# A graph attention pass: the maxima go to DRAM, and the values are summed first, in the bank in which the logits are then finished

## Chip, cores and metric

One core of one Trainium2 chip runs the whole program. The metric is device time in microseconds (us) of one execution. Engines are named as the profile names them: PE is TensorE, PEld its weight loads, DVE VectorE, ACT ScalarE, POOL GpSimd, SP SyncE; SPq and ACTq are DMA issues from those queues.

## Reference

Four graph layers in a row on 12500 nodes of 64 features and 212500 edges sorted by destination. The change concerns the last one:

```python
x = hood_coords
d = gelu(layer_norm(x @ Wd1 + bd1, g1, b1))
d = gelu(layer_norm(d @ Wd2 + bd2, g2, b2))
w1, w2, w3 = features @ W1, features @ W2, features @ W3
logits = w1[target] - w2[source] + d
seg_max = segment_max(logits, target)
e = exp(logits - seg_max[target])
denom = segment_sum(e, target)
out = segment_sum(e / denom[target] * (w3[source] + d), target)
```

## The kernel before

Earlier passes build each layer's sums; during four of them the edge features d are computed and stored in DRAM (edge_d), feature by edge. The last pass, number 7, is the attention. It works on 208 groups of 8 chunks of 128 edges (GROUP = 8, GROUPS = 208), one turn of a loop holding two groups. Of the 8 chunks of a group (k = 2j + s) the four with s = 0 lie on partitions 0 to 63 and those with s = 1 on partitions 64 to 127 of a 128 x 512 tile, so that one instruction treats 1024 edges. Buffers come in two halves, h = c % 2 for group c.

Each engine has its own program, written out by hand, and keeps its own order; semaphores tie them together.

- SP, attention_loads(c, h): eight loads of rows of w1 (w1_win), then edge_d (dt_in), the destinations (dst_ab) and the masks. The next but one group's loads start when values_ready says that the group's buffers are free.
- GpSimd: eight gathers (L648) of 128 table rows a group, 128 wide: columns 0 to 63 hold -w2 of the source, 64 to 127 hold w3. They wait for ScalarE's copy of the indices (idx_ready).
- TensorE, for group c in this order: values(c) puts d and the eight value products into the PSUM bank value; turn_back(c-1) transposes the running sums; logits(c+1) puts d (L1808), the eight gathered products (L1814) and, after turn_maxima(c-1), the eight products of w1 with one-hot columns (L1825) into the bank logit[h]. Between these pieces, at eight places called between(), stand the eight collected chunks of group c-2 (collect: L1799, and for s = 1 a one-column product into star, L1795).
- VectorE, attention_group: a scan for the running maximum (L1467), add(0), L1471, add(1), the subtractions L1474 (shift_ready) and L1475 (excess_ready), a copy, add(2), one-hot tiles and more adds, then two scans with a product between them: L1490, L1493 (probability times value), L1499. add(k) adds the collected chunk k of group c-2 to the sums (L1151) and waits for its matmul.
- ScalarE, for group c: after values_ready the indices of the next turn (L924); sums_back(c-1), two copies out of PSUM (L910, L912); after shift_ready and excess_ready the two exponentials (L928, L930); maxima_back(c-1) (L916).

The maxima of the running scan are needed for one node only, which lies on the border between the two halves of the edges: star_sel picks its last edge, and the one-column products L1795 collect its maximum in PSUM over the whole pass.

TensorE's order in one group, as the loop writes it:

```python
values(c, h, between)
if not at_start(c):
    turn_back(c - 1, 1 - h, between)
logits(c + 1, t + h, 1 - h, between, lambda: turn_maxima(c - 1, 1 - h))
```

Of the kernel before, what the change touches and what calls it, by code (L numbers as in the profile page):

```python
# [17 lines left out]
D = 64  # L18
# [133 lines left out]
def build(nc, a):  # L152
# [3 lines left out]
    with ctx:  # L156
# [3 lines left out]
        def sem(name):  # L160
            return ctx.enter_context(nc.semaphore(name))
# [8 lines left out]
        mask_d = dram("mask_d", [2, HALF])  # L170
        x_d = dram("x_d", [NP, D])
# [33 lines left out]
        centred = sb("centred", [P, 2])  # L205
        small = sb("small", [P, 16])
# [54 lines left out]
        m_rows = [sflat[:, 1024 + 256 * x:1280 + 256 * x].rearrange("p (j w) -> p j w", j=4) for x in range(2)]  # L261
# [46 lines left out]
        value = psum[:, 2, :]  # L308
        o_back, s_back, m_back = psum[:, 3, :], psum[:, 4, :], psum[:, 3, :]
        star = psum[0:D, 7, 0:1]  # L310
# [80 lines left out]
        o_copied = sem("o_copied")  # L391
        m_turned = sem("m_turned")
        rows_ready = sem("rows_ready")
        pw_ready = sem("pw_ready")
        next_loaded = sem("next_loaded")
# [30 lines left out]
        def _(sp):  # L426
# [156 lines left out]

            def attention_loads(c, h):
# [24 lines left out]


# [101 lines left out]
        def _(act):  # L712
# [191 lines left out]
            def sums_back(c, x):  # L904

                act.wait_ge(turned_back, c + 1)
                if not (isinstance(c, int) and c < 2):

                    act.wait_ge(summed, PASS0(7) + (c - 1) * GROUP)
                act.copy(os_rows[x][:, :, :, 0:64], o_back.rearrange("p (j s w) -> p j s w", j=4, s=2))\  # L910
                    .then_inc(o_copied, 1)
                act.copy(os_rows[x][:, :, :, 64:128], s_back.rearrange("p (j s w) -> p j s w", j=4, s=2))  # L912
# [6 lines left out]
            for t in turns(act, TURNS):  # L919
                for h in range(2):  # L920
                    c = 2 * t + h

                    act.wait_ge(values_ready, c + 1)
                    act.copy(idx[:, 8 * h:8 * h + 8], src_i[:, bass.ds((t + 1) * K + 8 * h, 8)]).then_inc(idx_ready, 1)  # L924
                    if not at_start(c):
                        sums_back(c - 1, 1 - h)
                    act.wait_ge(shift_ready, c + 1)
                    act.activation(rr, rr, ACT.Exp).then_inc(factor_ready, 1)  # L928
                    act.wait_ge(excess_ready, c + 1)
                    act.activation(pp, pp, ACT.Exp).then_inc(p_ready, 1)  # L930
                    if not at_start(c):
                        maxima_back(c - 1, 1 - h)
            sums_back(GROUPS - 1, 1)
            maxima_back(GROUPS - 1, 1)
# [8 lines left out]
        def _(dve):  # L943
# [3 lines left out]
            def set_up():  # L947
# [22 lines left out]
                link(dve.tensor_scalar(l3_w[:, 0:64], l3_w[:, 0:64], -1.0, None, ALU.mult))  # L970
                link(dve.tensor_scalar(l0_minus[:, 0, :], l0_b[:], -1.0, None, ALU.mult))
# [429 lines left out]
            for h in range(2):  # L1401
# [13 lines left out]
            own.step(dve.tensor_scalar(star_sel, dst_i[:].rearrange("p (c s) -> p c s", s=2)[:, :, 1], border, None,  # L1415
                                       ALU.is_equal))
            own.wait()
            link(dve.tensor_tensor(star_sel, star_sel, weight[:].rearrange("p (c s) -> p c s", s=2)[:, :, 1], ALU.mult))
# [7 lines left out]
            dve.wait_ge(star_ready, 1)  # L1426

# [19 lines left out]
            def attention_group(t, h):  # L1447
# [14 lines left out]
                if not (isinstance(c, int) and c < 2):  # L1462

                    dve.wait_ge(m_turned, c - 1)
# [27 lines left out]
                dve.wait_ge(values_ready, c + 1)  # L1492
                dve.tensor_tensor(pw, pp, value, ALU.mult).then_inc(pw_ready, 1)  # L1493
# [25 lines left out]
            dve.wait_ge(fix_pe, 1)  # L1519
# [5 lines left out]
            link(dve.tensor_copy(fix[0:D, 1:2], star))  # L1525
# [10 lines left out]
            dve.wait_ge(fix_pe, 2)  # L1536
# [10 lines left out]
        def _(pe):  # L1547
# [238 lines left out]
            pe.matmul(star, zeros_b[:, 0:64], zeros_b[:, 0:1], start=True, stop=False)  # L1786

            def collect(c, x, k):
# [5 lines left out]
                if s == 1:  # L1794
                    pe.matmul(star, m_rows[x][:, j, :], star_sel[:, bass.ds(c * 4 + j, 1)], start=False, stop=False)  # L1795
# [6 lines left out]
            def logits(c, t, h, between, halfway=None):  # L1802
# [15 lines left out]
                if halfway:  # L1818
                    halfway()
# [26 lines left out]
            def turn_maxima(c, h):  # L1846

                pe.wait_ge(o_copied, c + 1)
                settle(pe)
                for j in range(4):  # L1850
                    last = pe.transpose(m_back[:, j * P:(j + 1) * P], mm[:, h, 1 + j * P:1 + (j + 1) * P], ident[:])
                last.then_inc(m_turned, 1)

            def values(c, h, between):

                between()
                if not at_start(c):

                    pe.wait_ge(pw_ready, c)
                pe.matmul(value, ident[:], dt_in[:, h, :], start=True, stop=False, skip_group_check=True)  # L1860
                for k in range(GROUP):
                    j, s = k // 2, k % 2
                    last = pe.matmul(value[s * D:(s + 1) * D, j * P:(j + 1) * P], gathered[:, h * GROUP + k, 64:128],  # L1863
                                     ident[:], start=False, stop=k == GROUP - 1, skip_group_check=True)
                    if k == GROUP // 2 - 1:
                        between()
                last.then_inc(values_ready, 1)

            logits(0, 0, 0, lambda: None)
            for t in turns(pe, TURNS, tail=1):  # L1870
                for h in range(2):
# [12 lines left out]
                    if not (isinstance(c, int) and c == GROUPS - 1):  # L1884
                        logits(c + 1, t + h, 1 - h, between,
                               None if at_start(c) else lambda: turn_maxima(c - 1, 1 - h))
                    else:
                        turn_maxima(c - 1, 1 - h)
# [5 lines left out]
            turn_maxima(GROUPS - 1, 1)  # L1894
            for k in range(GROUP):
                collect(GROUPS - 1, 1, k)
            pe.matmul(star, zeros_b[:, 0:64], zeros_b[:, 0:1], start=False, stop=True).then_inc(fix_pe, 1)

# [56 lines left out]
```

## Time and profile before

| | |
|---|---|
| runs, median of 3 | 17769.1 us (17767.83 to 17775.12) |
| the profiled execution's own time | 17785.84 us |
| its span | 17783.8 us |
| mean granted clock of TensorE | 0.876 |
| PE busy over the span | 12877.7 us, 72% |
| DVE busy | 10567.0 us, 59% |
| ACT busy | 3337.9 us, 19% |
| POOL busy | 11395.4 us, 64% |
| attention pass | about 15176 to 17705 us |

The shares are means over the span; the attention pass has its own. A busy time is the union of an engine's instructions, without register and semaphore instructions. The idle time ahead of an instruction is put down to what released it.

### The profile page before, as it was taken

To read this page: it belongs to the slowest core of one execution; us is meant where nothing else is said; L and a number is where in the kernel's file an instruction comes from. 1 tells how busy PE (TensorE), PEld (TensorE's weight loads), DVE (VectorE), ACT (ScalarE), POOL (GpSimd) and SP (SyncE) were. 2 spreads that over 40 slices of the span, in tenths; PEclk is the share of its full clock that TensorE was granted. 3 is DMA by queue.
4 is the path that set the end of the run, shared out by engine and by line. 5 is a ranking of instruction groups with operands and counts; after the bars stand their busy time and mean duration, and the time that the engine had idled before them with its cause. 6 is when DMAs were issued, how large, how long until landed. Compare 5 with 4: busy or idle time off the path is not lost.

```text
span 17783.8 us, 289327 instructions
## 1 busy us (share of the span) xinstructions
PE 12877.7 (72%) x54826; PEld 7133.5 (40%) x54826; DVE 10567.0 (59%) x32727; ACT 3337.9 (19%) x5926; POOL 11395.4 (64%) x11204
## 2 busy tenths in 40 slices
PE   5665333348887887777777778777656556999998
PEld 3332222223334333444454445333322223777776
DVE  6665333345555556655555555555555555788888
ACT  0000000010001000333323332333233332122222
POOL 5776666656665666455555555555567775777776
PEclk9999999999987997888888887988766665999999
DMA  7711111126654665555555555555411111555665
GB/s 307 286 26 17 9 9 9 9 66 178 178 167 130 179 178 136 167 183 183 184 164 185 181 184 146 157 156 155 119 37 33 33 33 41 147 153 153 153 153 123
DMA packets 1508275, 2269.36 MB, mean 128 GB/s; under 512 B 728651, under 2 KB 932811, under 8 KB 1488940
## 3 DMA queue, kind: packets, MB, share of 16 engines
q1 hardware_dynamic: 1065744, 1740.76, 30.6%
q0 software_dynamic: 417280, 476.00, 14.3%
q10 hardware_dynamic: 24348, 42.84, 0.7%
q8 instruction: 289, 4.73, 0.1%
q14 instruction: 614, 5.03, 0.1%
HBM read 1926.62 MB, written 331.85 MB: 127 GB/s over the span
## 4 chain that ended last, share of the span: by engine, by line
PE 60%; DVE 18%; issue 12%; DVEq 5%; DMA 3%; ACT 2%; POOL 0%; SPq 0%; POOLq 0%; ACTq 0%
PE psum L1644 19%; PE psum L1628 16%; DVE wide L1227 8%; PE psum L1799 4%; DVE ring L1141 3%; DVEq L1154 3%; PE psum L1700 3%; PE psum L1707 3%; PE psum L1825 3%; PE psum L1703 2%; PE psum L1814 2%; DVE agg L1151 2%; DMA a_d<-wide 1%; PE psum L1588 1%; PE psum L1863 1%
## 5 line engine op out<-in xcount | busy, mean ns | idle before, releaser
L648 POOL DMA_INDIRECT ring<-table,idx x10592 | 10485.7, 990 | 5330.7 <-issue 3093.2
L1628 PE MATMUL psum<-ring 128*64 128x128 f32 (+1 forms) x17856 | 4324.8, 355 | 4431.5 <-DVE ring L1141 2631.5
L1151 DVE TENSOR_TENSOR agg<-psum,agg 64x128 f32 (+1 forms) x10592 | 3004.8, 284 | 4503.1 <-PE psum L1628 4072.1
L1628 PEld LDWEIGHTS psum<-ring 128*64 128x64 f32 (+1 forms) x17856 | 2601.5, 186 | 6932.1 <-issue 4952.1
L1644 PE MATMUL psum<-xn_flat,stage 128*64 128x512 f32 (+3 forms) x8820 | 4412.8, 630 | 6.9 <-DMA xn_flat<-a_d 6.9
L1141 DVE TENSOR_SCALAR ring<-iota,dst_l,weight 128x128 f32<-128x128 f32 x7264 | 2513.2, 352 | 722.0 <-issue 720.0
L719 ACT COPY idx<-src_i 128x4 int32 (+1 forms) x2232 | 430.6, 193 | 10027.1 <-PE psum L1628 9985.2
L1644 PEld LDWEIGHTS psum<-xn_flat,stage 128*64 128x64 f32 (+1 forms) x8820 | 1418.0, 183 | 1495.2 <-issue 1453.1
L1227 DVE RECIPROCAL wide<-wide 128x512 f32<-128x512 f32 x416 | 1391.3, 3344 | 45.4 <-ACT wide L795 41.2
L673 POOL DMA_INDIRECT a_d<-wide x544 | 857.7, 1577 | 541.7 <-DMA a_d<-wide 510.1
L1306 DVE TENSOR_SCALAR wide<-psum,wide 128x128 f32<-128x128 f32 x544 | 190.9, 351 | 1258.1 <-PE psum L1724 1258.1
L1274 DVE TENSOR_SCALAR stage<-iota_b,hist_f 128x128 bf16<-128x128 bf16 x3344 | 846.8, 253 | 4.0 <-issue 2.3
L1275 DVE TENSOR_SCALAR hist_hi<-iota_b,hist_f 128x98 bf16<-128x98 bf16 x3344 | 847.0, 253 | 0.3
L1707 PE MATMUL psum<-hist_hi,stage 128*128 128x98 bf16 x3344 | 816.1, 244 | 1.4 <-DVE hist_hi L1275 0.5
L1707 PEld LDWEIGHTS psum<-hist_hi,stage 128*128 128x128 bf16 x3344 | 334.9, 100 | 890.6 <-issue 611.4
L801 ACT ACT_TABLE_LOAD x416 | 533.7, 1283 | 238.2 <-DVE wide L1229 232.0
L1700 PE MATMUL psum<-wide,mlp 6*128 6x512 f32 (+1 forms) x832 | 574.5, 777 | 1.7 <-ACT wide L801 0.8
L1141 DVE TENSOR_SCALAR ring<-iota,dst_l 128x128 f32<-128x128 f32 x1664 | 476.2, 295 | 145.9 <-issue 145.9
L1703 PE MATMUL psum<-wide,blk 128*128 128x512 f32 x832 | 536.5, 731 | 22.9 <-ACT wide L791 19.6
L795 ACT ACT_TABLE_LOAD x415 | 532.4, 1283 | 7.9 <-issue 0.5
L791 ACT ACTIVATE wide<-psum,centred 128x512 f32<-128x512 f32 x416 | 285.8, 687 | 1151.2 <-PE psum L1700 1149.2
L1825 PE MATMUL psum<-wide 128*64 128x128 f32 x3328 | 494.6, 282 | 0.0
(249 smaller groups left out, 11923.0 us busy)
## 6 DMA issues: line engine op xcount, KB each, us to landing
xn_flat<-a_d SPq DMA_DIRECT2D x1960, 512.0 KB
a_d<-wide SPq DMA_DIRECT2D x9, 25088.0 KB
ring<-table,idx POOLq DMA_INDIRECT x10592
wide<-in_dst_rows SPq DMA_DIRECT2D x208, 512.0 KB
stage<-table SPq DMA_DIRECT2D x490, 128.0 KB
wide<-w_table SPq DMA_DIRECT2D x1664, 32.0 KB
wide<-edge_d SPq DMA_DIRECT2D x208, 256.0 KB
wide<-mask_d SPq DMA_DIRECT2D x416, 128.0 KB
```

What stands on the lines that cost most here:

```text
L648: pool.indirect_dma_start(gathered[:, k, 0:PASS_WIDTH[q]], None, table, bass.IndirectOffsetOnAxis(ap=idx[:, k:k + 1], axis=0))\
L673: pool.indirect_dma_start(cells, bass.IndirectOffsetOnAxis(ap=sc_idx[x][:, k:k + 1], axis=0), sc_val[x][:, k:k + 1], None, compute_op=ALU. ...
L1141: dve.tensor_scalar(onehot[:, k % 4, :], iota[:], dst_l[:, bass.ds(col, 1)], scale, ALU.is_equal, ALU.mult).then_inc(onehot_ready, 1)
L1151: dve.tensor_tensor(to, (window3[k % 2] if q == 7 else window[k % 4])[0:w], to, ALU.add).then_inc(added, 1)
L1227: own.step(dve.reciprocal(e_sd, e_sd))
L1275: dve.tensor_scalar(hist_hi[:, k % HIST_RING, :], iota_b[:, 0:BLOCKS], hist_f[:, 1, k:k + 1], None, ALU.is_equal).then_inc(hist_ready, 1)
L1628: pe.matmul(window[k % 4][0:w], gathered[:, k, 0:w], onehot[:, k % 4, :], start=True, stop=True)\
L1644: last = pe.matmul(dense[x][0:w, 0:cols], t_ring(job % SLOTS, w)[:, j, :], a_ring[:, e % SLOTS, j, 0:cols], start=job == 0 and j == 0, sto ...
L1700: pe.matmul(e_prod, w, x, start=True, stop=True).then_inc(e_mm, 1)
L1703: pe.matmul(e_var, blk[:], e_sq, start=True, stop=True).then_inc(e_mm, 1)
L1707: pe.matmul(hist, hist_lo[:, k % HIST_RING, :], hist_hi[:, k % HIST_RING, :], start=False, stop=False)\
L1825: last = pe.matmul(to, w1_win[:, h * GROUP + k, :], spread[:, 4 * s + j, :], start=False, stop=k == GROUP - 1, skip_group_check=True)
```

## The change

Four things are changed together. The values are no longer summed in a bank of their own: start_logits(c+1) puts d and the value products into logit[h], ScalarE copies the bank to SBUF (keep_values, semaphore values_kept), and finish_logits(c+1) adds to the same bank the gathered products, whose table columns now hold -w2 - w3, and the w1 products. VectorE's product takes the values from SBUF. The transposes of the maxima, their copy and the star products go; ScalarE issues one DMA a group that stores the maxima in DRAM (m_d), and at the end SP loads one column of it, whose place (star_at) is counted during the set-up of the pass. SP's loads wait for that count (star_known), and then for logits_ready in place of values_ready. ScalarE's order changes: indices after logits_ready, then the exponentials, the store, keep_values(c+1), sums_back(c-1).

```diff
+        values_s = [xn_flat[:, BLOCKS * D:BLOCKS * D + GCOLS], sflat[:, GROUP * P:GROUP * P + GCOLS]]
...
+            sp.wait_ge(star_known, 1)
...
-                    sp.wait_ge(values_ready, c - 1)
+                    sp.wait_ge(logits_ready, c - 1)
...
+            for h in range(2):
+                sp.wait_ge(m_stored[h], 16 * TURNS)
+            sp.dma_start(star[:], m_d[D:P, bass.ds(at, 1)], allow_slow_non_contiguous=True).then_inc(star_loaded, 16)
...
-            def maxima_back(c, x):
-                act.wait_ge(m_turned, c + 1)
-                act.copy(m_rows[x], m_back.rearrange("p (j s w) -> p j s w", j=4, s=2)[:, :, 1, :])\
...
+            def keep_values(c, x):
+                act.wait_ge(values_ready, c + 1)
+                if not (isinstance(c, int) and c < 2):
+                    act.wait_ge(pw_ready, c - 1)
+                act.copy(values_s[x], logit[x]).then_inc(values_kept, 1)
...
-                    act.wait_ge(values_ready, c + 1)
+                    act.wait_ge(logits_ready, c + 1)
                     act.copy(idx[:, 8 * h:8 * h + 8], src_i[:, bass.ds((t + 1) * K + 8 * h, 8)]).then_inc(idx_ready, 1)
-                    if not at_start(c):
-                        sums_back(c - 1, 1 - h)
                     act.wait_ge(shift_ready, c + 1)
                     act.activation(rr, rr, ACT.Exp).then_inc(factor_ready, 1)
                     act.wait_ge(excess_ready, c + 1)
                     act.activation(pp, pp, ACT.Exp).then_inc(p_ready, 1)
+                    act.dma_start(m_d[:, bass.ds(c * GCOLS, GCOLS)], mm[:, h, 1:GCOLS + 1]).then_inc(m_stored[h], 16)
+                    if not (isinstance(c, int) and c == GROUPS - 1):
+                        keep_values(c + 1, 1 - h)
                     if not at_start(c):
-                        maxima_back(c - 1, 1 - h)
+                        sums_back(c - 1, 1 - h)
...
+                link(dve.tensor_tensor(l3_w[:, 0:64], l3_w[:, 0:64], l3_w[:, 64:128], ALU.subtract))
...
-                dve.wait_ge(values_ready, c + 1)
-                dve.tensor_tensor(pw, pp, value, ALU.mult).then_inc(pw_ready, 1)
+                dve.wait_ge(values_kept, c + 1)
+                dve.tensor_tensor(pw, pp, values_s[h], ALU.mult).then_inc(pw_ready, 1)
...
-                if s == 1:
-                    pe.matmul(star, m_rows[x][:, j, :], star_sel[:, bass.ds(c * 4 + j, 1)], start=False, stop=False)
...
-            def logits(c, t, h, between, halfway=None):
+            def start_logits(c, t, h, between):
 
                 pe.wait_ge(in3[h], 16 * IN3 * (t + 1))
...
                         pe.wait_ge(gathered_s[h * GROUP + k], 16 * (TURN0(7) + t + 1))
+                        last = pe.matmul(to, gathered[:, h * GROUP + k, 64:128], ident[:], start=False,
+                                         stop=k == GROUP - 1, skip_group_check=True)
+                        if k == GROUP - 1:
+                            last.then_inc(values_ready, 1)
+                        if j == 3:
+                            between()
+
+            def finish_logits(c, t, h, between):
+
+                pe.wait_ge(values_kept, c + 1)
+                for s in range(2):
+                    for j in range(4):
+                        k = 2 * j + s
+                        to = logit[h][s * D:(s + 1) * D, j * P:(j + 1) * P]
                         pe.matmul(to, gathered[:, h * GROUP + k, 0:64], ident[:], start=False, stop=False,
                                   skip_group_check=True)
                         if j == 3:
                             between()
...
-                pe.matmul(value, ident[:], dt_in[:, h, :], start=True, stop=False, skip_group_check=True)
-                for k in range(GROUP):
-                    j, s = k // 2, k % 2
-                    last = pe.matmul(value[s * D:(s + 1) * D, j * P:(j + 1) * P], gathered[:, h * GROUP + k, 64:128],
-                                     ident[:], start=False, stop=k == GROUP - 1, skip_group_check=True)
...
-                    values(c, h, between)
+                    last = isinstance(c, int) and c == GROUPS - 1
+                    if not last:
+                        start_logits(c + 1, t + h, 1 - h, between)
                     if not at_start(c):
                         turn_back(c - 1, 1 - h, between)
...
+                    if not last:
+                        finish_logits(c + 1, t + h, 1 - h, between)
```

## Rows read from the trace of the kernel before

**Rows 1.** Windows: TensorE, its weight loads, VectorE, ScalarE, GpSimd busy; granted clock; DMA.
```profile
...
2400.00:3600.00 1200.00, 402.82 (x2068) 282.53 (x2068) 435.84 (x1922) 14.29 (x74) 756.39 (x591) 1.00 0.16 8
5000.00:6000.00 1000.00, 820.44 (x3069) 385.01 (x3067) 577.76 (x2529) 87.72 (x214) 640.11 (x675) 0.83 0.54 153
15300.00:17500.00 2200.00, 2200.00 (x16074) 1608.87 (x16074) 1896.32 (x3655) 492.07 (x1097) 1750.70 (x1463) 1.00 0.60 152
...
```
**Rows 2.** Chain of waits from 15500 to 17300 us, by line.
```profile
...
by line: PE psum L1799 26.2%; PE psum L1825 18.1%; PE psum L1814 16.5%; PE psum L1863 9.7%; PE psum L1808 7.1%; PE psum L1860 7.1%; PE psum L1839 4.8%; PE psum L1851 3.6%; PE psum L1842 3.6%; PE psum L1795 3.2%
...
```
**Rows 3.** Groups from 15300 to 17500 us: busy us, mean ns; idle before, releasers.
```profile
...
L648 POOL DMA_INDIRECT ring<-table,idx x1463 | 1752.3, 1198 | 449.6 <-issue 421.6 <-ACT idx L924 28.0
...
```
**Rows 4.** Timeline of one attention group: start us, us, engine, line, operation.
```profile
...
16508.49 0.68 DVE L1474 TENSOR_TENSOR wide<-wide 128x512 f32<-128x512 f32 x1
...
16508.66 0.65 PE L1839 MATMUL psum<-ident,wide 128*128 128x128 f32 x4
...
16508.91 4.09 SPq L592 DMA_DIRECT2D wide<-w_table  x8
...
16509.08 0.68 DVE L1475 TENSOR_TENSOR wide<-psum,wide 128x512 f32<-128x512 f32 x1
...
16509.22 0.94 POOL L648 DMA_INDIRECT ring<-table,idx  x1 [0.30 <-ACT idx L924]
...
16510.10 0.58 ACT L910 COPY stage<-psum 128x512 f32<-128x512 f32 x1 [1.04 <-PE psum L1842]
...
16510.44 1.02 PE L1808 MATMUL psum<-wide,ident 128*128 128x512 f32 x2
...
16511.06 0.64 ACT L928 ACTIVATE wide<-wide 128x512 f32<-128x512 f32 x1
...
16511.39 1.09 PE L1814 MATMUL psum<-ident,ring 128*64 128x128 f32 x8
...
16511.59 0.63 ACT L930 ACTIVATE wide<-wide 128x512 f32<-128x512 f32 x1
...
16512.41 0.49 PE L1799 MATMUL psum<-wide 128*128 128x128 f32 x2
...
16512.83 0.76 PE L1814 MATMUL psum<-ident,ring 128*64 128x128 f32 x5
...
16513.25 1.27 DVE L1490 TENSOR_TENSOR_SCAN wide<-wide 128x512 f32<-128x512 f32 x1
...
16513.35 1.93 POOL L648 DMA_INDIRECT ring<-table,idx  x1 [0.30 <-issue]
...
16513.84 0.49 PE L1799 MATMUL psum<-wide 128*128 128x128 f32 x2
...
16514.30 1.19 SPq L601 DMA_DIRECT2D wide<-mask_d  x2
16514.47 0.29 DVE L1151 TENSOR_TENSOR agg<-psum,agg 128x128 f32 x1
...
16514.70 0.65 PE L1825 MATMUL psum<-wide 128*64 128x128 f32 x4
...
16515.28 0.49 PE L1799 MATMUL psum<-wide 128*128 128x128 f32 x2
...
16519.06 0.66 PE L1863 MATMUL psum<-ident,ring 128*64 128x128 f32 x8
...
16520.70 0.33 PE L1839 MATMUL psum<-ident,wide 128*128 128x128 f32 x1
...
```
**Rows 5.** Timeline in an earlier pass: ScalarE's DMA issue beside its own instruction.
```profile
...
9412.41 0.69 ACT L791 ACTIVATE wide<-psum,centred 128x512 f32<-128x512 f32 x1 [2.17 <-PE psum L1700]
9412.56 0.29 ACTq L831 DMA_DIRECT2D wide<-in_edge_attr  x1
...
```
**Rows 6.** Timeline at the start of the attention pass.
```profile
...
15176.33 3.99 SPq L592 DMA_DIRECT2D wide<-w_table  x8
...
15190.53 0.06 DVE L1425 MEMSET wide<- 128x1 f32 x1
...
```

More of the change, by code:

```diff
@@ L170, in build @@
         mask_d = dram("mask_d", [2, HALF])
+        m_d = dram("m_d", [P, HALF])
         x_d = dram("x_d", [NP, D])
@@ L205, in build @@
         centred = sb("centred", [P, 2])
+        star = sb("star", [D, 1])
+        star_at = sb("star_at", [1, 1], I32)
         small = sb("small", [P, 16])
@@ L307, in build @@
         logit = [psum[:, 0, :], psum[:, 1, :]]
-        value = psum[:, 2, :]
-        o_back, s_back, m_back = psum[:, 3, :], psum[:, 4, :], psum[:, 3, :]
-        star = psum[0:D, 7, 0:1]
+        values_s = [xn_flat[:, BLOCKS * D:BLOCKS * D + GCOLS], sflat[:, GROUP * P:GROUP * P + GCOLS]]
+        o_back, s_back = psum[:, 3, :], psum[:, 4, :]
+        star_count = psum[0:1, 7, 0:1]
         dense = [psum[:, 2 + x, :] for x in range(2)]
@@ L390, in build @@
         turned_back = sem("turned_back")
-        o_copied = sem("o_copied")
-        m_turned = sem("m_turned")
+        m_stored = [sem("m_stored0"), sem("m_stored1")]
+        star_counted = sem("star_counted")
+        star_known = sem("star_known")
+        star_loaded = sem("star_loaded")
         rows_ready = sem("rows_ready")
         pw_ready = sem("pw_ready")
+        values_kept = sem("values_kept")
         next_loaded = sem("next_loaded")
@@ L608, in _ @@
                     attention_loads(c, h)
+            at = nc.values_load_multi_w_load_instructions(
+                star_at[0:1, 0:1], engines=[mybir.EngineType.SP], min_val=0, max_val=HALF - 1,
+                skip_runtime_bounds_check_because="an edge of the second half")[1][0]
+            for h in range(2):
+                sp.wait_ge(m_stored[h], 16 * TURNS)
+            sp.dma_start(star[:], m_d[D:P, bass.ds(at, 1)], allow_slow_non_contiguous=True).then_inc(star_loaded, 16)
             rows = a["out"][0:(STEPS - 1) * SC, :].rearrange("(i b p) d -> i p b d", b=SB, p=P)
@@ L1414, in _ @@
             own.wait()
[L1415 to L1418, printed above, removed]
+            count = small[:, 6:7]
+            link(dve.tensor_scalar(star_sel, dst_i[:].rearrange("p (c s) -> p c s", s=2)[:, :, 1], border, None,
+                                   ALU.is_equal))
+            link(dve.tensor_reduce(count, star_sel, AX.X, ALU.add))
+            dve.memset(small[:, 7:8], 1.0).then_inc(star_counted, 1)
             link(dve.scalar_tensor_tensor(pd, dst_i[:], iota_p[:], dst_l[:], ALU.add, ALU.subtract))
@@ L1426, in _ @@
             dve.wait_ge(star_ready, 1)
+            dve.wait_ge(star_counted, 2)
+            dve.tensor_scalar(star_at[:], star_count, -1.0, None, ALU.add).then_inc(star_known, 1)
             def spread_out(c, h, t, s):
@@ L1785, in _ @@
             pe.wait_ge(star_ready, 1)
-            pe.matmul(star, zeros_b[:, 0:64], zeros_b[:, 0:1], start=True, stop=False)
+            pe.wait_ge(star_counted, 1)
+            pe.matmul(star_count, small[:, 6:7], small[:, 7:8], start=True, stop=True).then_inc(star_counted, 1)
             def collect(c, x, k):
@@ L1844, in turn_back @@
                 between()
[L1846 to L1859, printed above, removed]
-                pe.matmul(value, ident[:], dt_in[:, h, :], start=True, stop=False, skip_group_check=True)
-                for k in range(GROUP):
-                    j, s = k // 2, k % 2
-                    last = pe.matmul(value[s * D:(s + 1) * D, j * P:(j + 1) * P], gathered[:, h * GROUP + k, 64:128],
-                                     ident[:], start=False, stop=k == GROUP - 1, skip_group_check=True)
[L1865 to L1869, printed above, removed]
+            start_logits(0, 0, 0, lambda: None)
+            finish_logits(0, 0, 0, lambda: None)
             for t in turns(pe, TURNS, tail=1):
```

27 lines of the change are left out of this document (8 added, 19 removed).

## The prediction

> **What bounds the kernel now.** I read the page first, then its stages by windows, then the chain of waits, the groups and the timeline of the attention pass, which is the only stage that the change touches inside a loop. That pass is the 208 groups of 1024 edges near the end of the span. In 2200 us of it TensorE is busy for 2200 us at a granted clock of 1.00, VectorE for 1896, GpSimd for 1751 [rows 1]. The chain of waits through it is TensorE alone: its ten lines there add up to 99.9% [rows 2]. One group takes 12.04 us: its transposes L1839 start at 16508.66 and the next group's at 16520.70 [rows 4]. So 208 groups are 2506 us, and 0.1 us in a group is 21 us in the end.
>
> The reader is to see two more things. GpSimd is nearly as full as TensorE: a gather takes 1198 ns, and 422 us "issue" over 1463 gathers is 0.29 us between two, so eight take 8 x (1.20 + 0.29) = 11.9 us; its only true wait is 28.0 us over 183 groups, 0.15 us each [rows 3]. And the gathers are stretched by VectorE: the one that starts at 16509.22, under a VectorE instruction that reads PSUM and SBUF, takes 0.94 us; the one at 16513.35, 0.1 us after the start of a scan with both inputs in SBUF, takes 1.93 [rows 4]. Eight at 0.94 would be 8 x 1.23 = 9.9 us, so 2.0 us of each group are such stretching.
>
> **What the change takes from TensorE.** Its chain has L1860, the second copy of the edge features into PSUM (7.1%), L1851, the transposes of the maxima (3.6%), and L1795, the star products (3.2%) [rows 2]: 13.9% of 12.04 us is 1.67 us.
>
> What is given back is in the order of the value matmuls. Today L1863 alternates between the outputs on partitions 0 to 63 and 64 to 127 (k = 0, 1, 2 ...), and four of them (x8 instructions) take 0.66 us. In the new start_logits they run with s outside, as L1814 does, whose four take 1.02 us from 16511.39 to 16512.41 [rows 4]. L1863's whole share of the chain is 9.7%, 1.17 us for eight [rows 2], against 2.03 for eight in L1814's way: 0.9 us more. The net is 12.04 - 1.67 + 0.86 = 11.23 us.
>
> The same from the spacing of starts, which I need for the order [rows 4]: the 512-column product L1808 0.95 us (16510.44 to 16511.39); four L1814 1.02, or 1.01 for the second four (16512.83 to 16513.84); one collected chunk L1799 0.42 (to 16512.83); turn_back from L1839 to L1808, with its two chunks, 1.78, of which one star product goes, a quarter of the 3.2% [rows 2] or 0.1, so 1.68; two L1825 0.58 (16514.70 to 16515.28); four L1825, of L1814's shape, 1.02. The new group is: start_logits 0.95 + 1.02 + 0.42 + 1.01 + 0.42 = 3.82; turn_back 1.68; finish_logits 1.02 + 0.42 + 1.01 + 0.42 + 0.58 + 0.42 + 0.58 + 0.42 + 1.02 = 5.89. Together 11.39 us. Between the two, TensorE's work is 11.3 us, only 0.7 less than now. Were it never to wait, the gain would be 0.7 x 208 = 150 us.
>
> **What the change puts on the path.** finish_logits(c+1) waits for ScalarE's copy of the values (values_kept). On ScalarE's queue that copy stands behind both exponentials of group c and the store of the maxima. Those wait for VectorE's subtractions L1474 and L1475, and VectorE does add(0) before L1471 and add(1) before L1474. Each add needs one collected chunk. Today chunk 0 is the first thing in values(); now it comes after the 512-column product and four matmuls, and chunk 1 after four more. So the chain, from the start of L1808 at t = 0 [rows 4]: chunk 1 starts at 0.95 + 1.02 + 0.42 + 1.01 = 3.40. VectorE's add L1151 starts 0.63 after its chunk (16513.84 to 16514.47) and takes 0.29: 4.32. L1474 from there, L1475 0.60 later (16508.49 to 16509.08) for 0.68: 5.60. A hand-over is 0.14 (the chunk's 0.49 ends at 16514.33, the add starts at 16514.47): the second exponential starts at 5.74, the next ScalarE instruction 0.53 later (16511.06 to 16511.59): 6.27. The copy is like L910, 0.58: 6.85, and with a hand-over TensorE starts finish_logits at 6.99. It was ready at 3.82 + 1.68 = 5.50. Stall 1.5 us, and the period is 6.99 + 5.89 = 12.88 us. One of the pieces on this chain (the 1.01) still holds a star product's 0.1 us, so I take 12.8.
>
> The store of the maxima: the trace has no such store in this pass. A ScalarE-issued DMA takes 0.29 us of issue and runs beside an ACTIVATE that started 0.15 us before it [rows 5], so it lies under the exponential: 0 from below. From above it stands in line with its 0.3 to 0.4: 13.2. I take 0, the row being the nearest. Its 256 KB a group are 21 GB/s beside 152, at a DMA share of 0.60 [rows 1]; bandwidth is not out. But the row loads, issued right after the logits now, are issued to the end 6.6 us after their first (16508.91 to 16514.30 + 1.19) [rows 4], so at t = 6.8, and must be there at 12.8. Today they have 7.0 us to the next L1808 at 16522.48, one period after 16510.44, and TensorE never waits. So they cost nothing, or at most 1.0 us a group were all 7.0 used; I take nothing, as no row shows a wait for them here.
>
> On GpSimd the indices of group c+2 are now released after logits(c), not after values(c), which ends about 3 us later in TensorE's order (two chunks, L1860 and L1863 lie between): its 0.15 us of waiting goes. VectorE's L1493 becomes a product of two SBUF operands and can stretch a gather as the scan did: below 0, above its own 0.68 us (as L1475), so 11.9 to 12.6 us a group. I take 0.2, since most instructions of this length catch no gather at its start: hidden under 12.8. The Trainium skill (SBUF — State Buffer, Who interferes with whom) has it that a VectorE instruction with two SBUF inputs contends with a GpSimd instruction that reads SBUF; by that rule L1493 joins the others, and GpSimd would be nearest to a bound of its own, the second rival below; the trace's 1.93 against 0.94 us agrees with it.
>
> Outside the loop: SP's first loads start at 15176.33, and VectorE's set-up ends at 15190.6 [rows 6]. Now SP waits for that end, so the first group waits for loads that come after it: 6.6 us of issue and some 2 of landing (an estimate), +9 us, once; at least 6.6, at most 6.6 + 7.0, the landing of above. The new count, its matmul and the fetch of one column are single instructions under 2 us; the end I set at 0.
>
> **Sum.** (12.8 - 12.04) x 208 = 158, + 9 = 167 us, on the profiled run's 17785.8 us (span 17783.8 and 2 around it), whose own time is 16.7 over the median 17769.1 of the runs. On the median: 17936; I say 17930.
>
> **The rivals.** *Faster:* the copy is there before TensorE wants it, because VectorE gets through its subtractions without waiting on chunks 0 and 1. For it speaks that the two exponentials need only 1.2 us. The period is 11.3 plus the stall, so a stall under 0.7 decides the sign. GpSimd then stands at 11.9 with today's stretching: 17769 - 29 + 9 = 17749; only if its gathers miss the scans can it go to 11.3 and 17620. Against it speaks that both adds stand ahead of the subtractions in program order.
> *GpSimd becomes the bound:* VectorE's locked instructions fall on more gathers, 12.6 (17894) and, with a chain that passes over the late gathers into the copy, up to 13.3 (18040). The late row loads give the like.
> *No change:* the stall is just what TensorE saves: 17740 to 17800.
> *The clock:* TensorE now stands still 1.5 us in each 12.8, 88% busy. In 5000:6000, at 82% busy, the granted clock is 0.83; in 2400:3600, at 34%, it is 1.00 [rows 1]. So the share alone does not decide, and short stops need not cost it. At 0.83 the 3.40 and 5.89 us of the chain become 11.2, the period 14.7: 18330. The Trainium skill (TensorE: Matmul & The Clock Gate, Part 1) states that the clock follows how busy the engine has been lately; the first of these two rows agrees, the second shows no loss.
>
> **How the numbers follow.** The copy on the chain, 12.5 to 13.1 us a group, 17870 to 18000: 0.60. GpSimd or the row loads as bound, to 18080: 0.12. No change: 0.08. Faster: 0.15. Clock: 0.05. The range leaves out the faster case and the clock, 0.20: 17740 to 18080. Slower by over 0.2% (36 us, about what this kernel's timing can tell): 0.77; within: 0.08; faster: 0.15.
>
> **What would show it.** Value matmuls in fours of about 1.0 us; TensorE idle about 1.5 us in a group, ended by ScalarE's copy, right before the gathered logits; VectorE's first two adds waiting on L1799 by over 1 us in total more than now; the clock at 1.00; gathers near 1.2 us. I am wrong if TensorE never waits for the copy (then faster), if the wait ahead of its 512-column product is for row loads, or if the clock falls.

## The result, and the profile after

The change makes the kernel slower by 1.5%: 18029.2 us (18017.3 to 18051.1) against 17769.6, ratio 1.0147 [1.0129, 1.0165], 260 us. The profiled execution took 18024.57 us (span 18022.8), 239 us over that of before. The forecast was 17930, its range ended at 18080. Lines have moved in the new file: L1808 is now L1827, L1863 is L1833, L1814 is L1847, L1825 is L1856, L1799 is L1818, the adds L1151 are L1168, L1474 and L1475 are L1494 and L1495, L1490 and L1493 are L1510 and L1513, the gathers L648 are L662.

First the windows: the same long stretch as in [rows 1], and then two single groups beside each other. Columns as there.

```profile
...
15300.00:17500.00 2200.00, 1900.95 (x12314) 1429.64 (x12312) 1744.63 (x3332) 499.36 (x1001) 1464.63 (x1333) 0.98 0.58 159
...
15346.68:15359.52 12.84, 11.21 (x75) 8.45 (x74) 10.52 (x21) 2.99 (x6) 8.74 (x8) 1.00 0.61 164
15359.52:15373.89 14.37, 12.74 (x76) 9.57 (x75) 10.47 (x21) 2.99 (x6) 8.75 (x8) 0.88 0.52 149
...
```

TensorE was never idle here before; now it stands still for 299 of 2200 us. The undisturbed group takes 12.84 us, of which TensorE works 11.21. The one behind it takes 14.37 with the same instructions and the same 1.63 us of idle time: its granted clock is 0.88, which is the lower of the clock's two levels (1.2 GHz) for part of the group. The clock record has 21 such stretches between 15300 and 17500 us and had none there before; each begins 8.5 to 8.7 us after its group's L1827, behind the stop for the copy, which ends at 6.95. Of 165 groups between two starts of L1827 the mean is 13.22 us, against 12.04.

The timeline of one group, to be read against [rows 4]:

```profile
...
16503.31 3.96 SPq L599 DMA_DIRECT2D wide<-w_table  x8
...
16503.36 1.12 PE L1827 MATMUL psum<-wide,ident 128*128 128x512 f32 x2 [0.23 <-DMA wide<-mask_d]
16504.27 0.94 POOL L662 DMA_INDIRECT ring<-table,idx  x1 [1.97 <-ACT idx L940]
...
16504.41 1.09 PE L1833 MATMUL psum<-ident,ring 128*64 128x128 f32 x8
...
16506.87 0.49 PE L1818 MATMUL psum<-ring,stage 128*128 128x128 f32 x2
...
16507.49 0.29 DVE L1168 TENSOR_TENSOR agg<-psum,agg 128x128 f32 x1 [0.46 <-PE psum L1818]
...
16507.70 0.68 DVE L1494 TENSOR_TENSOR wide<-wide 128x512 f32<-128x512 f32 x1
...
16508.30 0.68 DVE L1495 TENSOR_TENSOR wide<-psum,wide 128x512 f32<-128x512 f32 x1
...
16509.01 0.63 ACT L944 ACTIVATE wide<-wide 128x512 f32<-128x512 f32 x1
16509.08 1.18 SPq L608 DMA_DIRECT2D wide<-mask_d  x2
16509.15 0.36 ACTq L945 DMA_DIRECT2D m_d<-wide  x1
...
16509.67 0.59 ACT L932 COPY stage<-psum 128x512 f32<-128x512 f32 x1
...
16510.31 1.09 PE L1847 MATMUL psum<-ident,ring 128*64 128x128 f32 x8 [1.63 <-ACT stage L932]
...
16512.16 1.27 DVE L1510 TENSOR_TENSOR_SCAN wide<-wide 128x512 f32<-128x512 f32 x1
16512.36 1.83 POOL L662 DMA_INDIRECT ring<-table,idx  x1 [0.30 <-issue]
...
16515.18 1.09 PE L1856 MATMUL psum<-wide 128*64 128x128 f32 x8
...
16517.26 1.12 PE L1827 MATMUL psum<-wide,ident 128*128 128x512 f32 x2 [0.99 <-DMA wide<-mask_d]
...
```

With L1827 at t = 0, the second collected chunk starts at 3.51, VectorE's second add at 4.13, the second exponential at 5.65, the store at 5.79, the copy of the values at 6.31, and the gathered logits at 6.95 after a stop of 1.63 us. The next L1827 is late by another 0.99, for the last row loads. The waits say how often either happens, from 15300 to 17500 us (us in total, times, longest):

```profile
...
POOL ring L662 <- ACT idx L940: 374.0, 165, 3.5
...
PE psum L1847 <- ACT stage L932: 137.3, 84, 1.6
PE psum L1847 <- ACT xn_flat L932: 135.2, 83, 1.6
...
PE psum L1827 <- DMA wide<-mask_d: 25.1, 49, 1.3
...
```

The stop for the copy is in every group (84 + 83 times, one for each half), 272.5 us or 1.63 a group. The loads are late 49 times, 25.1 us or 0.15 a group on average. GpSimd waits 2.2 us a group for its indices (374.0 over 166 groups), and its row, against [rows 3], shows shorter gathers with more idle time:

```profile
...
L662 POOL DMA_INDIRECT ring<-table,idx x1333 | 1465.1, 1099 | 735.4 <-ACT idx L940 374.0 <-issue 361.4
...
```

The chain of waits from 15500 to 17300 us, which was TensorE alone in [rows 2], now passes through the loads and VectorE. Its shares are time on the way of the chain, not time to be won: the loads have 19.8% of it, while TensorE stood still for them for 25.1 us, 1.1%.

```profile
...
by line: DMA wide<-mask_d 19.8%; PE psum L1833 14.3%; PE psum L1818 14.2%; PE psum L1856 10.7%; PE psum L1847 10.5%; PE psum L1827 7.7%; issue 5.8%; DVE wide L1494 4.6%; ACT wide L942 2.9%; SPq L608 1.8%; ACTq L945 1.8%; ACT stage L932 1.4%
...
```

At the start of the pass, beside [rows 6]:

```profile
...
15175.16 3.99 SPq L599 DMA_DIRECT2D wide<-w_table  x8
...
15180.15 1.22 SPq L608 DMA_DIRECT2D wide<-mask_d  x2
...
15186.12 2.07 PE L1827 MATMUL psum<-wide,ident 128*128 128x512 f32 x2 [12.26 <-DMA wide<-mask_d]
...
```

VectorE's set-up ends at 15173.4, and the first product waits 12.3 us for loads that start after it. Before, the two were 0.3 us apart (15190.6 and 15190.85).

### The profile page after: what moved, and what is told of

Same layout as the page of the kernel before. It is cut to its first block, busy times and chain, and to the rows that moved or that the text cites. A ratio compares the mean times of both kernels' runs of the same rounds, so it can differ in the third digit from the quotient of the medians.

```text
span 18022.8 us, 283610 instructions
## 1 busy us (share of the span) xinstructions
PE 12736.8 (71%) x51914; PEld 7083.6 (39%) x51914; DVE 10594.9 (59%) x32730; ACT 3400.9 (19%) x5926; POOL 11238.4 (62%) x11204
## 4 chain that ended last, share of the span: by engine, by line
PE 54%; DVE 18%; issue 13%; DMA 6%; DVEq 5%; ACT 2%; SPq 1%; ACTq 0%; POOL 0%; POOLq 0%
PE psum L1664 19%; PE psum L1648 16%; DVE wide L1244 8%; DVEq L1171 3%; DVE ring L1158 3%; DMA wide<-mask_d 3%; PE psum L1720 3%; PE psum L1727 3%; PE psum L1723 2%; PE psum L1833 2%; PE psum L1818 2%; PE psum L1856 2%; PE psum L1847 2%; DVE agg L1168 2%; DMA a_d<-wide 1%
## 5 line engine op out<-in xcount | busy, mean ns | idle before, releaser
L662 POOL DMA_INDIRECT ring<-table,idx x10592 | 10328.6, 975 | 5733.1 <-issue 3052.8
L1168 DVE TENSOR_TENSOR agg<-psum,agg 64x128 f32 (+1 forms) x10592 | 3010.0, 284 | 4716.8 <-PE psum L1648 4058.3
L1847 PE MATMUL psum<-ident,ring 128*64 128x128 f32 x3328 | 468.8, 286 | 337.5 <-ACT stage L932 170.6
L1847 PEld LDWEIGHTS psum<-ident,ring 128*64 128x64 f32 x3328 | 365.0, 140 | 402.1 <-ACT stage L932 190.4
```

Source lines behind the costliest of these rows:

```text
L662: pool.indirect_dma_start(gathered[:, k, 0:PASS_WIDTH[q]], None, table, bass.IndirectOffsetOnAxis(ap=idx[:, k:k + 1], axis=0))\
L1168: dve.tensor_tensor(to, (window3[k % 2] if q == 7 else window[k % 4])[0:w], to, ALU.add).then_inc(added, 1)
```

## Experiments

Each ratio is against the kernel before on the same chip, where its median lay between 17769.6 and 17798.5 us; the kernel after stands at 1.0147. A ratio is known to about 0.0017 either way, 30 us, and kernels that ran on different chips are compared by their ratios.

**The two parts apart.** *The maxima alone:* the kernel before with the store, the count and the fetched column, but without the transposes of the maxima, their copy and the star products; values() and logits() stay as they were.

> The kernel before with the maxima's part of the change alone: stored to DRAM, no transposes, copies and star products for them; values and logits as before, value matmuls alternating. TensorE's group falls from 12.04 by 0.5 + 0.6 to 10.9 us. Theory 3 (GpSimd needs 11.9 us a group for eight gathers stretched by VectorE and holds the pass then): 11.9, so -30 us, and +12 us for the later start of the first loads: 17750. Rival (the stretching adapts, TensorE or VectorE stays the bound): 10.9 to 11.4 us, 17550 to 17650.

Measured 17595.8 us, ratio 0.9898 [0.9882, 0.9915]: 185 us faster. Its windows and GpSimd's row:

```profile
...
15300.00:17500.00 2200.00, 2193.97 (x14974) 1534.72 (x14972) 2039.59 (x3944) 456.97 (x987) 1696.63 (x1568) 1.00 0.70 187
...
```

```profile
...
L662 POOL DMA_INDIRECT ring<-table,idx x1568 | 1697.6, 1083 | 488.4 <-issue 449.3 <-ACT idx L933 39.1
...
```

TensorE stays full, and the median group, from one start of its 512-column product to the next, takes 11.09 us. GpSimd did not hold it at 11.9: the gathers' mean fell from 1198 to 1083 ns. Fewer of them are stretched: 452 of 1462 gathers took over 1.3 us before, 192 of 1567 do here, though VectorE does the same work in each group. This part alone is faster than the kernel before; the values part, in the form that it has in the change, turns that into a loss. The two ratios are 2.5% apart, some 440 us.

*The order of the value matmuls alone*, in the kernel before:

```diff
-                for k in range(GROUP):
-                    j, s = k // 2, k % 2
+                for n in range(GROUP):
+                    s, j = n // 4, n % 4
+                    k = 2 * j + s
```

> The kernel before with nothing changed but the order of its eight value matmuls: four on partitions 0 to 63, then four on 64 to 127. Theory 1's term for the order: +0.9 us a group on a TensorE that never waits, 12.9 us, 17955 us. Rival (order costs nothing): 17770.

Measured 17961.4, ratio 1.0101 [1.0084, 1.0118], with no wait anywhere. Its TensorE, from the timeline:

```profile
...
16499.90 1.02 PE L1808 MATMUL psum<-wide,ident 128*128 128x512 f32 x2
...
16508.52 1.09 PE L1864 MATMUL psum<-ident,ring 128*64 128x128 f32 x8
...
16512.81 1.02 PE L1808 MATMUL psum<-wide,ident 128*128 128x512 f32 x2
...
```

The group takes 12.91 us, 0.87 more than 12.04, and 0.87 x 208 = 181 us is what the runs show. So the order alone costs as much as L1860's removal gives (7.1% of 12.04, 0.86).

*The alternating order in the kernel after:*

```diff
-                for s in range(2):
-                    for j in range(4):
+                for j in range(4):
+                    for s in range(2):
                         k = 2 * j + s
...
-                        if j == 3:
+                        if k % 4 == 3:
                             between()
```

> The kernel after, with the value matmuls in the order of before (the two halves of the partitions in turn), chunks still behind the fourth and the eighth. Theory 1: the eight take 1.1 to 1.2 us in place of 2.0, chunk 1 and all behind it come 0.9 us earlier, the stall stays 1.6 us: the group goes from 13.2 to about 12.3, 17840 us. Rival (the order of the halves costs nothing, since TensorE waits anyway): the stall grows by what the matmuls save, time within 40 us of 18029.

Measured 17895.6, ratio 1.0067 [1.0050, 1.0084]. Waits of TensorE from 15300 to 17500 us, as above:

```profile
...
PE psum L1847 <- ACT xn_flat L932: 143.1, 88, 1.7
PE psum L1847 <- ACT stage L932: 142.3, 87, 1.7
PE psum L1827 <- DMA wide<-mask_d: 46.3, 82, 1.4
...
```

Undisturbed groups fall from 12.84 to 11.98 us, the 0.86 again (TensorE, one group):

```profile
...
15562.26 1.12 PE L1827 MATMUL psum<-wide,ident 128*128 128x512 f32 x2
...
15574.24 1.13 PE L1827 MATMUL psum<-wide,ident 128*128 128x512 f32 x2
...
```

The stop stays, as all that stands ahead of the copy moves with the matmuls. The low stretches of the clock (25 here) move with it: they begin 7.6 to 7.9 us after L1827 in place of 8.5 to 8.7. The mean group, 12.52 us, gains less: the loads are late more often.

**The row loads.** *A small store* (16 columns a group in place of 512; the border node's correction then reads a column that is stored):

```diff
-act.dma_start(m_d[:, bass.ds(c * GCOLS, GCOLS)], mm[:, h, 1:GCOLS + 1])
+act.dma_start(m_d[:, bass.ds(c * GCOLS, 16)], mm[:, h, 1:17])
```

> The kernel after, storing 16 columns of the maxima a group in place of 512 (8 KB in place of 256 KB, the same instruction); the correction of the one border node then reads a stored column that isn't its own. If the store's traffic slows the row loads: the wait ahead of the 512-column product goes, about 17955 us. If their late issue does (theory 2): within 30 us of 18029. In both the stall ahead of L1847 stays 1.6 us.

Measured 18019.6, ratio 1.0131 [1.0114, 1.0148], which is not apart from the kernel after. But its profile is: first its windows, then TensorE's wait for loads.

```profile
...
15300.00:17500.00 2200.00, 1926.01 (x12361) 1450.82 (x12361) 1750.98 (x3341) 499.57 (x1002) 1460.43 (x1337) 0.97 0.55 140
...
```

```profile
...
PE psum L1827 <- DMA wide<-mask_d: 1.3, 3, 0.6
...
```

The waits for loads are all but gone (25.1 to 1.3 us), so without the store's traffic the loads land in time, late as they are issued. The clock record has 35 low stretches in place of 21, and the time is as before.

*The destinations' load ahead of SP's wait for shift_ready:*

```diff
-                    sp.wait_ge(shift_ready, c - 1)
                 sp.dma_start(dst_ab[:, h], ...)
+                if not (isinstance(c, int) and c < 2):
+                    sp.wait_ge(shift_ready, c - 1)
```

> The kernel after, with SP's load of the destinations ahead of its wait for VectorE's L1494; only the two mask loads stay behind it. Theory 2 (the waits ahead of the 512-column product, 0.35 us a group, come from row loads that are issued after L1494, which the change has made late): the loads land some 0.5 us or more earlier, that wait goes and the group falls to 12.85: about 17955 us; the stall ahead of L1847 stays 1.6 us. Rival (landing is slow for the traffic of the maxima store, not for late issue): no change, within 30 us of 18029.

Measured 17999.2, ratio 1.0118 [1.0101, 1.0135]. TensorE's waits for loads are down to 1.9 us here too. So the store's traffic and the late issue make the loads late together: taking away either is enough. With 26 low stretches the mean group falls from 13.22 to 13.08 us, 29 us in all; the time agrees with that but can't show it, as the two intervals overlap.

*The edge features on a semaphore of their own* (dt3), loaded first, as soon as values_ready says that the group's values are summed; start_logits waits for them alone, and finish_logits for the other eleven loads ahead of L1856:

```diff
+                sp.dma_start(dt_in[:, h, :], edge_d[:, ...]).then_inc(dt3[h], 16)
...
             def start_logits(c, t, h, between):
-                pe.wait_ge(in3[h], 16 * IN3 * (t + 1))
+                pe.wait_ge(dt3[h], 16 * (t + 1))
```

> The kernel after, with the edge features of a group loaded first and on a semaphore of their own; start_logits waits for them alone, the other eleven loads are waited for ahead of the w1 products. Theory 2 sharpened: start_logits asks for all twelve loads one group after logits_ready releases them, 6.6 us of issue and about 6 of landing, and this is the 0.35 us of waiting ahead of the 512-column product. Then that wait goes, the 1.6 us stall for the copy stays: 12.85 us a group, about 17955. Rival (the wait only takes up time that the copy would take): within 30 us of 18029.

Measured 18021.8, ratio 1.0135 [1.0118, 1.0152]: next to nothing. Its windows are the long stretch and two neighbouring groups; the waits are those of TensorE.

```profile
...
15300.00:17500.00 2200.00, 1927.39 (x12371) 1451.14 (x12370) 1751.67 (x3342) 499.59 (x1002) 1463.02 (x1338) 0.97 0.60 159
15343.37:15356.20 12.83, 11.20 (x75) 8.45 (x74) 10.43 (x21) 2.99 (x6) 8.74 (x8) 1.00 0.54 165
15356.20:15370.57 14.37, 12.74 (x75) 9.56 (x75) 10.56 (x21) 2.99 (x6) 8.74 (x8) 0.88 0.60 149
...
```

```profile
...
PE psum L1849 <- ACT stage L934: 137.2, 84, 1.6
PE psum L1849 <- ACT xn_flat L934: 135.2, 83, 1.6
PE psum L1835 <- DMA ring<-table,idx: 0.2, 1, 0.2
...
```

No load is waited for, the stop for the copy is unchanged, and still the mean group takes 13.16 us. The median is 12.84; 34 groups take 14.4, one for each low stretch: 34 x 1.53 / 166 = 0.31. Here, as with the small store, the clock takes back most of what the earlier loads give: its cost rises from 0.19 us a group (21 x 1.53 / 166) to 0.31, where the loads had cost 0.15. Why there are more low stretches in these two profiles is not shown.

**The clock.** This became the open question: is it the stop that lowers it? The last kernel is the one just above with five dummy products into an unused bank ahead of the wait for the copy:

```diff
             def finish_logits(c, t, h, between):
+                if not (isinstance(c, int) and c < 2):
+                    for k in range(5):
+                        pe.matmul(psum[0:D, 2, 0:P], gathered[:, h * GROUP + k, 64:128], ident[:], start=True, stop=True)
                 pe.wait_ge(values_kept, c + 1)
```

> The kernel after the change, with the edge features on a semaphore of their own (so no wait for row loads), and with five dummy products of a gathered tile into an unused PSUM bank in front of the wait for ScalarE's copy, so that TensorE works through most of its stop of 1.63 us. Five take about 0.55 to 0.65 us on the grouped form's spacing of 0.11 to 0.13 us. In the same kernel without them 34 stretches at the lower clock level lie between 15300 and 17500 us, each makes one group 14.37 instead of 12.84 us, and the mean period is 13.16. Theory A, the stops bring the lower clock, and shorter stops bring it less often: fewer groups of 14.4 us, at best none, mean period 12.84 to 13.0, ratio 1.010 to 1.012 against 1.0135. Theory B, the lower clock does not hang on the stops: as many groups of 14.4, mean period 13.16, ratio 1.0135. Theory C, the products are in the way (they outlast the stop): period above 13.16.

Measured 17968.7, ratio 1.0101 [1.0084, 1.0118]. Windows, and one group's stop:

```profile
...
15300.00:17500.00 2200.00, 2131.65 (x14385) 1629.00 (x14384) 1792.98 (x3425) 513.05 (x1029) 1499.21 (x1371) 1.00 0.62 163
...
```

```profile
...
16500.22 1.13 PE L1829 MATMUL psum<-wide,ident 128*128 128x512 f32 x2
...
16505.47 1.31 PE L1846 MATMUL psum<-ident,ring 128*64 128x128 f32 x10
...
16507.16 1.09 PE L1853 MATMUL psum<-ident,ring 128*64 128x128 f32 x8 [0.39 <-ACT xn_flat L934]
...
16513.05 1.12 PE L1829 MATMUL psum<-wide,ident 128*128 128x512 f32 x2
...
```

The dummies took 1.31 us, twice what the expectation put (each product is two instructions). No stretch at the lower level is left in the long window, the mean group is 12.85 us, and the kernel is 0.34% faster for doing more work: 0.31 x 208 = 65 us, or 0.36%. The intervals of the two ratios only just meet at 1.0118, but the traces bear it out: from the first 512-column product of the pass to the last it is 2656.0 us here and 2720.4 without the dummies, 64 less. So the stop of 1.6 us does bring the lower clock, in that kernel in about one group in five.

**The stop for the copy.** *Chunks earlier:* the two collected chunks before the 512-column product and right after it, in place of after the fourth and eighth value matmul, in the kernel after.

```diff
+                between()
                 pe.matmul(logit[h], ident[:], dt_in[:, h, :], start=True, ...)
+                between()
                 for s in range(2):
...
-                        if j == 3:
-                            between()
```

> The kernel after, with the first two collected chunks put ahead of and right behind the 512-column product of start_logits in place of behind its fourth and eighth value matmul. Theory 1 (the chain from chunk 1 over VectorE's subtractions and the exponentials to ScalarE's copy sets the stall of TensorE): chunk 1 starts at 0.42 + 0.95 = 1.4 us in place of 3.4, the copy is there 1.5 to 2 us earlier, TensorE's 1.6 us stall ahead of L1847 goes, the group falls from 13.2 to 11.9 (GpSimd's own need) or a little more: about 17770 us. Rival (the row loads or GpSimd hold the pass, the stall only takes up their time): the wait moves to ahead of the 512-column product or the gathered values, and the time stays within 60 us of 18029.

Measured 17931.4, ratio 1.0083 [1.0066, 1.0099]. Windows, then TensorE's waits:

```profile
...
15300.00:17500.00 2200.00, 1921.18 (x12869) 1487.81 (x12867) 1817.72 (x3480) 528.67 (x1044) 1438.22 (x1392) 0.94 0.64 166
...
```

```profile
...
PE psum L1818 <- DMA wide<-mask_d: 226.8, 100, 5.4
PE psum L1847 <- ACT xn_flat L932: 33.8, 59, 0.6
PE psum L1847 <- ACT stage L932: 8.6, 13, 1.1
...
```

The stop for the copy fell from 272 to 42 us, and waits for row loads rose from 25 to 227. Those stops are longer, and the granted clock is 0.94. So the loads are a second limit right behind the copy: SP issues all twelve of a group's loads after logits_ready, and they are wanted one group later at its start. The row that waits is L1818, the first chunk: in this version it stands behind the wait for the loads, so that late loads hold up VectorE's first add as well.

*Both limits at once*, the edge features apart and the chunks early:

> The edge features apart and the first two collected chunks early. Theory 1, without the loads that hid it in a2: the stall for the copy goes, TensorE's own 11.3 to 11.5 us a group hold the pass: about 17680, 0.6% or more under before. Rival (GpSimd or VectorE hold it near 12): 17780. If the loads were not what held a2: 17930 as a2.

Measured 17665.6, ratio 0.9937 [0.9920, 0.9954]. Windows, and the chain of waits from 15500 to 17300 us:

```profile
...
15300.00:17500.00 2200.00, 2060.99 (x14169) 1572.80 (x14167) 1979.54 (x3831) 582.39 (x1151) 1650.75 (x1532) 1.00 0.73 182
...
```

```profile
...
by line: POOL ring L664 61.4%; issue 23.4%; DMA ring<-table,idx 5.7%; PE psum L1859 2.3%; PE psum L1820 2.2%; PE psum L1849 2.1%; PE psum L1837 1.2%; PE psum L1873 0.6%; PE psum L1876 0.5%; POOLq L107 0.4%; ACT idx L942 0.2%; ACTq L942 0.0%
...
```

By the ratios one remedy alone gives 0.1%, which is within the noise, the other 0.6%, the two together 2.1%, some 370 us. The mean group takes 11.50 us instead of 12.84 + 0.31, the clock stays up, and the gathers are the chain now. So the whole change with these two mendings is 0.6% faster than the kernel before.

*Combinations.* Chunks early, alternating order and destinations first, with all loads on one semaphore:

> The kernel after with three of its edits mended together: chunks early, value matmuls alternating, destinations loaded ahead of the wait. TensorE's work is 11.3 - 0.9 = 10.4 us; the copy then comes at about 4.9 us against TensorE's 4.6: stall at most 0.5. So the group is held by GpSimd (theory 3: 11.9 us, 17755 us); without that bound it would be 10.9 to 11.4 and 17550 to 17650.

Measured 17854.6, ratio 1.0043 [1.0026, 1.0059]; TensorE waits 220.2 us for row loads, so it stays behind that limit. The same with the edge features apart:

> All four mended: features apart, chunks early, value matmuls alternating, destinations ahead of SP's wait. TensorE's work is 10.5 us and the copy is in time within 0.3 us; GpSimd's eight gathers at 1.08 + 0.30 us need 11.0: about 11.1 us a group, 17600. Rival (chip-wide floor near 11.4 from VectorE's chain of adds and scans): 17670.

Measured 17700.4, ratio 0.9958 [0.9941, 0.9974]: no better than without the alternating order. TensorE's work is shorter, but GpSimd sets the pace there (98.7 us of TensorE's waits are for gathers, against 82.9), and the clock record has 11 low stretches where the other had none; the mean group is 11.58 us. And the edge features apart in the maxima-alone kernel:

> The maxima's part alone in the kernel before (17596), with the features apart as well. Its chain has 4.3% of waits for the row loads, 0.5 us a group: if those go, TensorE's 10.9 us or GpSimd's 11.0 hold: 17560 to 17580. If they only follow the start: 17596 as before.

Measured 17596.1, ratio 0.9898 [0.9881, 0.9914], the same as without: TensorE is full there, 2194 us of 2200 in the kernel without it. The 4.3% that the loads had in its chain were no time to be won, as TensorE waited 3.1 us for them in 2200. The best version tried is thus the maxima part alone, 17596 us.

## Why the prediction was right or wrong

The sign was right, and the copy on the chain was the main mechanism. Two terms that the sum put at nothing, the clock and the late loads, were not nothing. The measured 18029 lies above the 17870 to 18000 that the prediction gave to the copy on the chain; it is inside the whole range only by the stretch up to 18080, which was meant for GpSimd or the row loads as the bound. Two of its own signs of being wrong came true in part: a wait for row loads ahead of the 512-column product, in 49 of 166 groups, and a lower clock, in 21. The other signs were there: fours of 1.09 us, a stop of 1.63 us ended by the copy, and VectorE's first two adds waiting 0.90 and 0.46 us for their chunks; the gathers took 1.10 us, not 1.2. By its steps, in us over 208 groups:

| step | forecast | measured |
|---|---|---|
| TensorE's work and the stop, a group | 12.8 (+158) | 12.84 (+166) |
| lower clock | 0, a rival at 0.05 | 0.19 a group (+40) |
| late row loads | 0, at most 1.0 a group | 0.15 a group (+31) |
| start of the pass | +9 | +12 |
| sum | +167 | +249, against 239 in the profiled runs |

**TensorE's work.** 11.23 and 11.39 us were forecast, and 11.3 taken; 11.21 were measured. The value matmuls in fours took 1.09 us each, and the order alone was confirmed at 0.87. The rows: x8 L1863 0.66 us before [rows 4], x8 L1833 1.09 after. The Trainium skill (TensorE: Matmul & The Clock Gate, Part 3) states that small matmuls in different tiles of the array run beside each other; the trace agrees, as two products in turn have their outputs on different halves of the partitions only in the first case.

**The chain to the copy.** Chunk 1 at 3.40 against 3.51, the copy's release of TensorE at 6.99 against 6.95, stop 1.5 against 1.63. The store hid beside the exponential, as [rows 5] suggested: 0.36 us of issue. The period was worked out at 12.88 and set at 12.8 for a star product in one of its pieces; the measured 12.84 lies between.

**The clock is the step that failed most plainly.** "Short stops need not cost it" was drawn from a stretch at 34% busy with clock 1.00, and the only loss weighed was one to 0.83 throughout. The measured case lies between: 0.98 in the long window, 21 stretches at the lower level that cost 1.53 us each, 0.19 us a group. Filling the stops took such stretches away, from 34 groups to none, so it is the stops that cause them. The Trainium skill (TensorE: Matmul & The Clock Gate, Part 1) states that the clock is set by how busy the engine has been lately; the two kernels with and without dummies agree, at 1.00 and 0.97.

**Row loads.** "Bandwidth is not out" was too quick: at a mean DMA share of 0.58 the loads were late 49 times with the whole store, and 3 times with a store of 16 columns. The bound of 1.0 a group held for the mean in the kernel after (0.15, the longest wait 1.3); in the kernel with early chunks the loads cost 226.8 us in 173 groups, 1.3 each. So the rival that took the stop away ("faster", TensorE never waiting for the copy) was priced wrongly at 17749: with most of the stop gone the kernel takes 17931, and with the load limit lifted as well 17666. The range also did not leave that rival out, as it says, since 17749 lies above its lower end of 17740.

**The start.** The landing of the last load took 15186.1 - 15181.4 = 4.7 us, not 2. The end, set at 0, grew by 1.8 us (from the last 512-column product to the end, 105.0 before and 106.8 after).

**GpSimd.** The wait for indices did not go; it grew from 0.15 to 2.2 us a group. Its gathers and the gaps between them take 11.0 us a group (1465.1 + 361.4 over 166), and the rest of the 13.2 it waits for the release that comes once a group, behind TensorE's last piece of the logits. This costs nothing, as GpSimd is not the bound there. That GpSimd would hold any version at 11.9 was wrong: the maxima-alone kernel runs at 11.09. The scan still stretches a gather (1.83 us at 16512.36, 0.2 after L1510's start), but which gathers meet a scan depends on the period.

**How the terms meet the difference.** In the profiled runs the 208 groups, from their first 512-column product to the last, take 2487.9 us before and 2729.9 after, 242 more; the three terms by the group add up to 237. The start adds 12 and the end 2. The set-up ended 17 us earlier in the execution of after, and 242 + 12 + 2 - 17 = 239. Those 17 us are not shown to be the change's: in the kernels made from the one after, which differ from it only behind that point, the set-up ended anywhere between 15167 and 15192 us.

**What stays open.** Why a stop lowers the clock in one group in eight in one kernel and in one in five in another is not shown. A different order on ScalarE or VectorE, in place of TensorE's, was not tried.

## What to carry to other kernels

Ask of a wait that you add not only how long it is but which limit stands next behind it: here the row loads stood right behind the copy (mean group 13.22 us with both, 12.65 with most of the copy's stop gone) and the gathers behind these (11.50), and one remedy alone gave 0.1% or 0.6% where two gave 2.1%. Price a short stop of TensorE that repeats at more than its own length, since the granted clock may fall in some of the rounds (here 0.2 to 0.3 us on top of 1.6). And split a change before judging it: one part gave 1.0%, the other took 2.5%.

## What the runs showed of the hardware

- A stop of 1.63 us in each 12.84 lowered TensorE's clock in 21 to 35 of some 166 groups, 1.53 us each, always behind the stop; with stops of 0.39 us in none, and the kernel with more matmuls was 0.34% faster.
- Eight 128-column products take 0.87 us longer when their outputs are grouped by half of the partitions than when the halves alternate (group of 12.91 us against 12.04, and 12.84 against 11.98).
- How far VectorE stretches the gathers depends on the schedule: their mean fell from 1198 to 1083 ns when the group went from 12.04 to 11.09 us, with the same VectorE work beside them (gathers over 1.3 us: 452 of 1462 before, 192 of 1567 after).
- A store of 256 KB a group, 19 of 159 GB/s (140 without it), raised the waits for other loads from 1.3 to 25.1 us in 2200, where these were issued late; issued earlier, they cost 1.9 us beside the whole store.
